# A gated recurrence: the input product accumulated in the banks of the recurrent sums

## The diff under test

- The product of the input with its weights goes into the bank in which the recurrent passes accumulate. Each chunk now has two banks, one per block of 16 steps in turn. A bank holds three sets of 16 x 8 columns (the product fills the first set, the recurrent passes of a step add to 8 columns in each of the three), then the sum, the gate and the argument of the tanh.
- The identity passes, ScalarE's evacuation and the cuts of the projection are gone. The bias is added in the sigmoid.
- The passes with the upper and the middle part of the weights read them in place, as every second bf16 of the fp32 array; only the third part has an array of its own. All cuts of the weights are now on VectorE, and ScalarE copies none.
- GpSimd cuts the coming x, in eight steps of a block; VectorE no longer does, and its pads are counted anew.
- The first pass of a step on chunks 1 to 3 waits for the tanh of that chunk. Chunk 1's sum, gate and argument move from SBUF to PSUM.

```diff
-        w_part = {m: sb(f"w{m}_part", [P, PARTS, CH, CH * P], bf16) for m in "zh"}
+        w_third = {m: sb(f"w{m}_third", [P, CH, CH * P], bf16) for m in "zh"}
...
-        set_bank = [pb(f"set_bank{j}") for j in chunks]
-
-        aux = [aux_s if j == 1 else pb(f"aux_bank{j}") for j in chunks]
-        in_bank = pb("in_bank")
+        bank = [[pb(f"bank{parity}{j}") for j in chunks] for parity in range(2)]
...
-        def part_sets(j):
-
-            return set_bank[j][:, 0:PARTS * B].rearrange("p (a c) -> p a c", a=PARTS)
...
+        def part_sets(slot, j):
+
+            parity, s = divmod(slot, BLK)
+            return bank[parity][j][:, 0:PARTS * SET].rearrange("p (a t c) -> p a t c", a=PARTS, t=BLK)[:, :, s, :]
...
-            return w_part[m][:, w, j, k * P:(k + 1) * P]
+            at = slice(k * P, (k + 1) * P)
+            return w_third[m][:, j, at] if w == PARTS - 1 else upper((w_whole, w_rest)[w][m][:, j, at])
...
+            SPLITS = {4: (1, 0), 5: (1, 1), 6: (1, 2), 8: (1, 3), 9: (2, 0), 10: (2, 1), 12: (2, 2), 13: (2, 3)}
...
-                    if r == 0 and has_block(last, parity, 1):
-
-                        pool.wait_ge(in_full, now + BLK + 4)
-                        split_input(1 - parity, q, 1)
...
+                    if splits:
+                        a, piece = SPLITS[s]
...
+                        split_x(lambda a: xpart[:, parity, a, steps, :], a, PIECE)
...
-            def open_step(slot):
-
-                parity, s = divmod(slot, BLK)
+            def multiply_state(slot, j, k, w):
+
+                return pe.matmul(part_sets(slot, j), w_block("h", w, j, k),
+                                 upper(hist[:, (slot - 1) % BODY, :, cols(k)]),
+                                 start=False, stop=False, skip_group_check=True)
...
-                for j in chunks:
-                    pe.matmul(part_sets(j), ident[:], upper(zpart[:, parity, s, :, cols(j)]),
-                              start=True, stop=False, skip_group_check=True)
...
+            def step(s_body, now):
+
+                arrived = 0
+                for i, (j, k, w) in enumerate(PASSES):
+                    if k == arrived:
+                        arrived += 1
+
+                        pe.wait_ge(h_split[k], now + 1)
+                    elif k == w == 0:
+
+                        pe.wait_ge(h_full[j], now)
+                    mm = multiply_state(s_body, j, k, w)
+                    if i == FINAL[j]:
+                        mm.then_inc(gate_mm[j], 1)
...
-            for j in chunks:
-                copy_w("z", j)
...
-                nc.scalar.activation(gate_pairs(j)[:, 1::2], aux[j][:, SUM_AT:SUM_AT + B], ACT.Sigmoid)\
-                    .then_inc(gated[j], 1)
+                nc.scalar.activation(gate_pairs(slot, j)[:, 1::2], gate_sum(slot, j), ACT.Sigmoid,
+                                     bias=bias_s[:, j:j + 1]).then_inc(gated[j], 1)
...
-                    if k == CH - 1 and has_block(last, parity, ahead):
-
-                        act.wait_ge(in_mm, now + 1 + BLK + CH)
-                        evacuate(in_bank, (parity + ahead) % 2, j)
...
+            for j in chunks:
+                split_w("h", j, 1)
+                split_w("h", j, 2)
...
-                        split_x(parity, [r], q)
```

More of the change, by code:

```diff
@@ L38, in cond_resid_kernel @@
     FINAL = {j: max(i for i, p in enumerate(PASSES) if p[0] == j) for j in chunks}
[L42 to L51, removed]
-    def dve_pads():
[L55 to L62, removed]
+    REFILL, EDGE, BEFORE, DVE_STEP, LATE, MOST = 128, 63, 31, 18, (4, 5, 6, 7, 8), 6
+    def dve_pads():
         out, place = [], BEFORE
         for step in range(T):
-            n = 0 if splits_x(step) else min(range(MOST), key=lambda n: (late(step, place + n), n))
+            n = next(n for n in range(MOST) if (EDGE - place - n) % REFILL not in LATE)
             out.append(n)
-            place += n + dve_size(step)
+            place += n + DVE_STEP
         return out
-    SUM_AT, GATE_AT, ARG_AT, AUX_COLS = 0, B, 3 * B, 5 * B
+    SET = BLK * B
+    SUM_AT = PARTS * SET
+    GATE_AT = SUM_AT + B
+    ARG_AT = GATE_AT + 2 * B
     def cols(j):
@@ L96, in cond_resid_kernel @@
         leak = sb("leak", [P, COLS], fp32)
-        ident = sb("ident", [P, P], bf16)
+        warm = sb("warm", [P, P], bf16)
         xpart = sb("xpart", [P, 2, PARTS, BLK, COLS], fp32)
         zu = sb("zu", [P, BODY, COLS, 2], fp32)
-        zpart = sb("zpart", [P, 2, BLK, PARTS, COLS], fp32)
         hist = sb("hist", [P, BODY, PARTS, COLS], fp32)
         ybuf = sb("ybuf", [P, 2, BLK, COLS], fp32)
-        aux_s = sb("aux_s", [P, AUX_COLS], fp32)
         arg_s = sb("arg_s", [P, 2 * B], fp32)
         spare = sb("spare", [P, MOST], fp32)
-        set_bank = [pb(f"set_bank{j}") for j in chunks]
-        aux = [aux_s if j == 1 else pb(f"aux_bank{j}") for j in chunks]
-        in_bank = pb("in_bank")
+        bank = [[pb(f"bank{parity}{j}") for j in chunks] for parity in range(2)]
         loaded_w = {m: [sem(f"loaded_w{m}{j}") for j in chunks] for m in "zh"}
@@ L117, in cond_resid_kernel @@
         stored_y = [sem(f"stored_y{i}") for i in range(2)]
-        zeroed = sem("zeroed")
-        ident_ready = sem("ident_ready")
+        warm_ready = sem("warm_ready")
         w_rests = sem("w_rests")
-        w_part01 = sem("w_part01")
-        w_part2 = {m: sem(f"w{m}_part2") for m in "zh"}
+        w_split = {m: sem(f"w{m}_split") for m in "zh"}
         leak_link = sem("leak_link")
@@ L127, in cond_resid_kernel @@
         in_mm = sem("in_mm")
-        in_full = sem("in_full")
-        in_rest = sem("in_rest")
-        in_split = sem("in_split")
         z_copied = sem("z_copied")
@@ L147, in upper, with gate_sum, gate_pairs, arg_pairs @@
             return ap.bitcast(bf16)[..., 1::2]
-        def part_sets(j):
-            return set_bank[j][:, 0:PARTS * B].rearrange("p (a c) -> p a c", a=PARTS)
[L153 to L157, removed]
+        def part_sets(slot, j):
+            parity, s = divmod(slot, BLK)
+            return bank[parity][j][:, 0:PARTS * SET].rearrange("p (a t c) -> p a t c", a=PARTS, t=BLK)[:, :, s, :]
+        def gate_sum(slot, j):
+            return bank[slot // BLK][j][:, SUM_AT:SUM_AT + B]
+        def gate_pairs(slot, j):
+            return bank[slot // BLK][j][:, GATE_AT:GATE_AT + 2 * B]
+        def arg_pairs(slot, j):
+            return arg_s[:, :] if j == CH - 1 else bank[slot // BLK][j][:, ARG_AT:ARG_AT + 2 * B]
         def w_block(m, w, j, k):
-            return w_part[m][:, w, j, k * P:(k + 1) * P]
+            at = slice(k * P, (k + 1) * P)
+            return w_third[m][:, j, at] if w == PARTS - 1 else upper((w_whole, w_rest)[w][m][:, j, at])
         def x_steps(at):
             return slice(at * COLS, (at + BLK) * COLS)
-        def input_product(s):
-            m = (s + CH) % BLK
-            return m // CH, m % CH, 1 if s + CH < BLK else 2
         def has_block(last, parity, ahead):
@@ L215, in _ @@
         def _(pool):
-            pool.memset(ident[:], 0.0).then_inc(zeroed, 1)
+            pool.memset(warm[:], 1.0).then_inc(warm_ready, 1)
             pool.memset(leak[:], 0.0).then_inc(leak_link, 1)
@@ L220, in _ @@
             pool.memset(ybuf[:, 0, 1], 0.0).then_inc(summed_y, BLK)
-            pool.wait_ge(zeroed, 1)
-            pool.affine_select(out=ident[:], in_=ident[:], compare_op=ALU.not_equal, fill=1.0, base=0,
-                               pattern=[[-1, P]], channel_multiplier=1).then_inc(ident_ready, 1)
             pool.wait_ge(loaded_c, 48)
@@ L246, in _, with split_x @@
             pool.tensor_tensor(zu[:, 0, :, 1], hist[:, BODY - 1, 0, :], leak[:], ALU.mult).then_inc(leaked, 1)
-            for j in chunks:
[L249 to L257, removed]
+            def split_x(at, a, count):
+                before = at(a - 1)
+                pool.tensor_tensor(at(a), before, upper(before), ALU.subtract)\
+                    .then_inc(x_rest if a == 1 else x_split, count)
+            pool.wait_ge(loaded_x[1], 16)
+            for k in chunks:
+                for a in (1, 2):
+                    if a == 2:
+                        pool.wait_ge(x_rest, BLK + PIECE * (k + 1))
+                    split_x(lambda a: xpart[:, 1, a, :, cols(k)], a, PIECE)
             def add_y(parity, q):
@@ L270, in emit @@
                     q, r = divmod(s, PIECE)
+                    splits = s in SPLITS and has_block(last, parity, 2)
                     if last and s_body == BODY - 1:
@@ L274, in emit @@
                             pool.wait_ge(h_full[j], now + 1)
-                    elif r != 2:
+                    elif splits or r == PIECE - 1:
                         pool.wait_ge(leaked, now + 2)
-                    if r == 0 and has_block(last, parity, 1):
-                        pool.wait_ge(in_full, now + BLK + 4)
-                        split_input(1 - parity, q, 1)
-                    if r == 1 and has_block(last, parity, 1):
```

(186 more changed lines are left out.)

## The program it belongs to

```python
def reference(x, cond_1024, L0_cond_W, L0_cond_b, L0_cond_alpha):
    def _L0_cond_ref(h_t, z, W, b, alpha):
        D = h_t.shape[-1]
        Wh = W[:, :D]
        Wz = W[:, D:]
        leak = 1.0 - alpha

        def step(h, z_t):
            gate = jax.nn.sigmoid(h @ Wh.T + z_t @ Wz.T + b)
            h_new = jnp.tanh(h * leak + gate * z_t)
            return (h_new, h_new)
        _, hs = jax.lax.scan(step, h_t, jnp.swapaxes(z, 0, 1))
        return jnp.swapaxes(hs, 0, 1)
    x = x + _L0_cond_ref(cond_1024, x, L0_cond_W, L0_cond_b, L0_cond_alpha)   # x: (8, 1024, 512)
    return x
```

## Where the time went without the edit

| | before |
|---|---|
| median of 3 runs | 2220.03 us (2218.24 to 2221.7) |
| the profiled execution's own time | 2217.4 us |
| its span | 2215.4 us |
| granted TensorE clock, mean (1 is full speed) | 0.989 |
| TensorE busy, matmul | 2051.5 us (93%) |
| TensorE busy, weight load | 1946.0 us (88%) |
| VectorE busy | 2071.1 us (93%) |
| ScalarE busy | 1294.3 us (58%) |
| GpSimd busy | 332.4 us (15%) |
| chain that ended last | VectorE 47%, TensorE 39%, ScalarE 8%, issue 6% |

### Profiler output for the unedited kernel

One profiled execution on the slowest core, in us unless ns is written; L12 is line 12 of the kernel. 1 busy time (PEld: TensorE's weight loads), 2 busy tenths in 40 slices (PEclk: granted clock), 3 DMA queues, 4 the chain that ended last, 5 costly groups with the idle time before them and its releaser, 6 DMA issues.

```text
span 2215.4 us, 157451 instructions
## 1 busy us (share of the span) xinstructions
PE 2051.5 (93%) x62504; PEld 1946.0 (88%) x62504; DVE 2071.1 (93%) x17974; ACT 1294.3 (58%) x8721; POOL 332.4 (15%) x785
## 2 busy tenths in 40 slices
PE   8999999999999999999999999999999999999997
PEld 8888888888888888888888888888888888888886
DVE  8999999999999999999999999999999999999998
ACT  5555555555555555555555555555555555555555
POOL 3111111111111111111111111111111111111110
PEclk9999999999999999999999999999999999999996
DMA  1000000000000000000000000000000000000000
GB/s 56 24 23 14 24 19 18 23 14 23 24 14 23 14 24 24 14 24 23 14 23 14 23 24 14 23 22 16 23 14 24 23 14 24 14 23 24 14 19 13
DMA packets 20748, 45.74 MB, mean 21 GB/s; under 512 B 2608, under 2 KB 2608, under 8 KB 20016
## 3 DMA queue, kind: packets, MB, share of 16 engines
q1 hardware_dynamic: 19584, 35.66, 4.9%
q10 hardware_dynamic: 432, 0.02, 0.0%
HBM read 18.89 MB, written 16.78 MB: 16 GB/s over the span
## 4 chain that ended last, share of the span: by engine, by line
DVE 47%; PE 39%; ACT 8%; issue 6%; DMA 0%; POOLq 0%; DVEq 0%
PE set_bank L347 39%; DVE aux_bank L532 15%; DVE aux_bank L542 14%; ACT aux_bank L417 8%; DVE arg_s L542 6%; DVE aux_s L542 4%; DVE hist L479 4%; DVE hist L485 3%; PE in_bank L301 0%; PE set_bank L310 0%; DVE wh_rest L462 0%; DMA wz_whole<-wz_dram 0%; DVE wz_part L467 0%; DVE wz_rest L462 0%; DVE zpart L508 0%
## 5 line engine op out<-in xcount | busy, mean ns | idle before, releaser
L347 PE MATMUL set_bank<-hist,wh_part 128*128 128x24 bf16 x49152 | 1404.9, 173 | 145.8 <-DVE hist L485 2.0
L347 PEld LDWEIGHTS set_bank<-hist,wh_part 128*128 128x128 bf16 x49152 | 1306.4, 96 | 243.9 <-DVE hist L485 243.4
L417 ACT ACTIVATE aux_bank<-aux_bank 128x8 f32<-128x8 f32 x3072 | 497.7, 162 | 868.5 <-DVE aux_bank L532 868.5
L532 DVE TENSOR_REDUCE aux_bank<-set_bank 128x8 f32<-128x24 f32 x3072 | 588.8, 192 | 136.7 <-PE set_bank L347 122.6
L301 PE MATMUL in_bank<-xpart,wz_part 128*128 128x128 bf16 x9072 | 669.6, 217 | 0.0
L485 DVE TENSOR_TENSOR hist<-hist 128x8 f32<-128x8 f32 x4092 | 613.5, 160 | 0.0
L479 DVE TENSOR_TENSOR hist<-hist 128x8 f32<-128x8 f32 x4092 | 584.3, 163 | 0.0
L301 PEld LDWEIGHTS in_bank<-xpart,wz_part 128*128 128x128 bf16 x9072 | 516.0, 96 | 0.2
L542 DVE TENSOR_TENSOR_SCAN aux_bank<-aux_bank,zu 128x16 f32<-128x16 f32 x2048 | 393.0, 192 | 0.0
L423 ACT ACTIVATE hist<-aux_bank 128x8 f32<-128x8 f32 x2048 | 356.1, 174 | 0.0
L256 POOL TENSOR_TENSOR zpart<-zpart 128x128 f32<-128x128 f32 x504 | 200.8, 398 | 861.6 <-DVE zu L489 442.3
(11 more groups left out here) (34 smaller groups left out, 228.7 us busy)
## 6 DMA issues: line engine op xcount, KB each, us to landing
xpart<-x_dram SPq DMA_DIRECT2D x64, 256.0 KB, 3.1
y_dram<-ybuf SPq DMA_DIRECT2D x64, 256.0 KB, 2.1
wz_whole<-wz_dram SPq DMA_DIRECT2D x4, 256.0 KB, 4.4
wh_whole<-wh_dram SPq DMA_DIRECT2D x4, 256.0 KB, 5.9
alpha_s<-alpha_dram ACTq DMA_DIRECT2D x1, 2.0 KB, 3.1
hist<-h_dram ACTq DMA_DIRECT2D x1, 16.0 KB, 3.7
bias_s<-bias_dram ACTq DMA_DIRECT2D x1, 2.0 KB, 4.5
```

The lines of the kernel that those rows point to most:

```text
L347: mm = pe.matmul(part_sets(j), w_block("h", w, j, k), upper(hist[:, before, :, cols(k)]), start=False, stop=(i == FINAL[j]), skip_group_ch ...
L417: nc.scalar.activation(gate_pairs(j)[:, 1::2], aux[j][:, SUM_AT:SUM_AT + B], ACT.Sigmoid)\
L532: dve.tensor_reduce(aux[j][:, SUM_AT:SUM_AT + B], part_sets(j).rearrange("p a c -> p c a"), AX.X, ALU.add).then_inc(pre_sum[j], 1)
```

## On the chip

Run time went up by 5.0%.

| | before | after |
|---|---|---|
| median | 2219.98 us | 2330.98 us (2330.58 to 2331.54, 4 runs) |
| ratio to before | | 1.0497, 95% interval 1.0484 to 1.051 |
| the profiled execution's own time | 2217.4 us | 2331.34 us |
| its span | 2215.4 us | 2329.4 us |
| granted TensorE clock, mean | 0.989 | 0.949 |

The kernel became 5.0% slower: 111 us, or 0.108 us in each of the 1024 steps. Busy times alone do not show why; VectorE's and ScalarE's moved by 0.5 to 0.9%, although VectorE lost 498 of its 500 splits of x and ScalarE 256 evacuations.

What follows compares the result with a forecast made beforehand. Bounds: the one-off start and a recurrent step repeated 1024 times. Sum: 2220 - 4 (start) + 1, and about 1 us back from the shorter queue in the first steps: 2216 us, range 2204 to 2236.

Steps and rivals of the forecast that it cites:

- slower weight loads: Recurrent passes, strongest slow case: loads at twice 26 ns per pass add 0.44 us per step, 2670 us; one chance in eight.
- 10 to 20 ns from the scan or the added waits: Recurrent step, smaller slow case: a loss of 10 to 20 ns per step, giving 2225 to 2235 us.
- The four identity passes: TensorE, each step: removing them gains nothing in steady state, since TensorE already waits 0.24 us for VectorE's split.
- The splits of x on VectorE: VectorE, half the steps: moving this 0.28 us split to GpSimd frees time that nobody uses.
- Weights read at a step of two elements: TensorE weight loads: the step looks not costly, as the projection's moving operand has it already at about 57 ns per pass.
- Chunk 1 in PSUM: Chunk 1's scan: 0.19 instead of 0.18 us, mostly hidden; estimated 0 to 5 ns per step, 0 to 5 us in all.
- The start saves 4 us: Before the first step, today at 19.89 us: weight splits and product would end near 16, 4 us less.

## Afterwards

### Why the prediction was wrong

**The main cause.** The kernel took 2330.98 instead of 2219.98 us because the bias moved into the sigmoid. ScalarE's activation takes 240 ns instead of 162 ns when it reads a bias column from SBUF, and the sigmoid is part of every one of the 1024 steps. With the bias left out of the sigmoid and all the rest of the change kept, the kernel took 2216.29 us; with the bias moved into the sigmoid of the old kernel and nothing else changed, it took 2327.68 us.

The Trainium skill, page "ScalarE: Activation LUTs", section "What ACT_TABLE_LOAD costs", says that each per-partition pointer operand of an activation adds about 93 ns to one with immediates. The runs here show 76 to 82 ns on 8 columns and 90 ns on 128 columns (349 against 259), so the trace agrees in the main.

**The step that failed.** The prediction went through what the change takes off each engine (identity passes, splits of x) and what it adds to TensorE's weight loads and to the scan. It never priced the one operand that the sigmoid gained. That term was set to nothing; it was 0.08 us for the first sigmoid of a step, which has nothing beside it, and 0.03 us more at the end of the step, where chunk 3's scan waits for its sigmoid (0.11 x 1024 = 113 us). The trace of the kernel before held a hint: ScalarE's evacuation of 128 columns, which read that bias, took 349 ns, and its copy of 128 columns without one 293 ns. The copy reads SBUF and not PSUM, so the hint was small: without the bias the evacuation itself took 259 ns.

**The range was too narrow on the slow side** for the same reason: the slow cases that it counted were slower weight loads (2670 us) and 10 to 20 ns from the scan or the added waits (2225 to 2235 us). Neither is what happened.

**The four identity passes were worth nothing in steady state: right.** Without them and without the bias, TensorE's wait before each step was 0.42 instead of 0.24 us, and the step was as long as before, 2.14 us.

**The splits of x on VectorE were worth nothing: right.** With them moved to GpSimd, and the bias out of the way, the step stayed at 2.14 us. This part of the change was not run alone, nor the next two; together they left the step as it was.

**Weights read at a step of two elements would not be slower: right.** The first passes of a step start 0.02 to 0.03 us apart, as before, and 26 of them take 0.84 against 0.83 us.

**Chunk 1 in PSUM costs 0 to 5 ns per step: it fits.** The mean step without the bias was 2.1415 us against 2.1391 us, in the 950 steps from the 30th. The 2.4 ns are the sum of all that is left of the change; how much of it is chunk 1's was not shown.

**The start saves 4 us: the mechanism was right, but the size hung on TensorE's clock.** The first step began at 18.35 instead of 19.89 us, a saving of 1.5 us. The forecast took 57 ns for a pass of the first product, as before the change; up to 13.2 us they took 107 ns, the pace of half the clock, and the trace's first entry of full speed stands at 13.29 us. In the run without the bias that entry stands at 10.59 us and the first step began at 16.99; in the run with the bias on chunk 1 alone they stand at 5.93 and at 15.46 us, close to the 16 us that were forecast. The instructions up to there are the same in the three runs.

**Without that one operand the sum would have held:** 2216.29 us measured, 2216 forecast. That it agrees to 0.3 us is luck: the start gave 2.9 and not 4 us (16.99 against 19.89), the 2.4 ns per step took 2.5 and not 1 us, and the two profiled executions are 1.1 us apart (2217.4 and 2216.34), the medians 3.7. Nor does it make the forecast right; the operand was in the diff.

### What to carry to other kernels

In a loop bound by latency, go through the diff operand by operand on every instruction of the chain: an instruction of the same shape with one more operand can take half as long again (240 instead of 162 ns). The bias belongs where it is paid seldom or beside other work: here the old kernel paid for it in 256 evacuations off the chain, the new one in 4096 sigmoids, of which those of chunk 0 alone cost 79.7 us and those of chunk 1 0.3 us. A cost on the same engine and line counts by the place of each instance in the step, which a run with the edit on one instance shows.

### What the runs showed of the hardware

The granted clock of TensorE fell to half for 3.4 us in 59 stretches of the kernel after, and in one of the kernel before (21.6 to 25.0 us), beside the end of each run. Two stretches of after, by window (busy time and count of PE, PEld, DVE, ACT, POOL, then the granted clock):

```profile
119.00:122.40 3.40, 2.70 (x83) 2.35 (x81) 3.17 (x30) 2.12 (x15) 0.40 (x1) 1.00 0.02 5
122.60:125.80 3.20, 3.20 (x88) 3.06 (x86) 2.76 (x23) 1.74 (x11) 0.40 (x1) 0.50 0.00 0
```

In the second the clock is 0.50, the level of 1.2 GHz. The step there takes 2.30 instead of 2.25 us (VectorE's last instruction of four steps):

```profile
120.08 0.19 DVE L448 TENSOR_TENSOR zu<-hist,leak 128x32 f32<-128x32 f32 x1
122.33 0.18 DVE L448 TENSOR_TENSOR zu<-hist,leak 128x32 f32<-128x32 f32 x1
124.61 0.18 DVE L448 TENSOR_TENSOR zu<-hist,leak 128x32 f32<-128x32 f32 x1
126.91 0.19 DVE L448 TENSOR_TENSOR zu<-hist,leak 128x32 f32<-128x32 f32 x1
```

All 93 longer steps lie at such stretches or at the end, and add about 4 us in all, so the lower mean clock of after (0.949) explains little of the 111 us. In the kernel without the bias, whose TensorE waits less (0.42 us before a step), the mean clock is 0.992; in the old kernel with the bias in the sigmoid, which still has the identity passes, it is 0.989 at nearly the same step of 2.25 us.

The passes write three runs of 8 columns, 512 bytes apart in a bank, at the pace of the 24 columns in a row of before: 48 of them start 25 ns apart in both kernels, but for the first and those that wait, and take 1.37 us from the first start to the last end. The weight loads start 25 ns apart too, and 24 columns alone would take about 11 ns (an estimate, 24/128 of the 57 ns of a pass of 128 columns), so a slower write could hide behind the loads.

The Trainium skill, page "Advanced Engine Details and Errata", section "PSUM Cachelines", says that any non-contiguous access pattern significantly slows down matmuls, and that every two consecutive elements should be contiguous for best throughput. Runs of 8 columns meet the second sentence; of the first, this case's trace shows no slowdown at 25 ns per pass, and no run here shows what the write alone costs.
